# A constant triangle for VectorE's comparisons, read from PSUM instead of SBUF

### Which function is being tuned?

```python
edge_index = jnp.stack([src, dst])
h = jnp.maximum(_layernorm(x, axis=-1), 0.0)
x = x + _L0_gnn_ref(h, edge_attr_32, src, dst, ...)   # gated convolution, batch norms over the edges
h = jnp.maximum(_layernorm(x, axis=-1), 0.0)
x = x + _L1_gnn_ref(h, edge_index, ...)               # mean of the neighbours
h = jnp.maximum(_layernorm(x, axis=-1), 0.0)
x = x + _L2_gnn_ref(h, ..., src, dst)                 # three masked hops
h = jnp.maximum(_layernorm(x, axis=-1), 0.0)
x = x + _L3_gnn_ref(h, edge_index, edge_attr_32, ...) # two-layer messages, mean
```

### What was edited?

The triangle is copied once, before the loop, from its SBUF tile to two rows of a PSUM tile. These two rows (512 bytes a partition) lie in the tile's second bank, which only the transposes ahead of the loop have used. The 1568 comparisons read the copy as their second tensor. All other operations, among them the small integer steps, keep their tiles.

```diff
--- before.py
+++ after.py
@@ -504,6 +504,7 @@
         slot_ps = [ps(f"slot_ps{j}", [P, G, P]) for j in range(2)]
         row_ps = ps("row_ps", [P, 16, P], bf16)
         numbers = row_ps[:, 0, 0:2 * NBK].bitcast(fp32)
+        after = row_ps[:, 8:10, :].rearrange("p a n -> p (a n)").bitcast(fp32)
         pair_rows = nc.dram_tensor("place_pair_rows", [ROWS // G, G * P], fp32).ap()
         dst_rows = nc.dram_tensor("place_dst_rows", [ROWS // G, G * P], bf16).ap()
         e_came = [sem(f"e_came{j}") for j in range(2)]
@@ -671,7 +672,7 @@
                     dve.sem_inc(gate, 1)
                     for t in range(G):
                         last = nc.vector.scalar_tensor_tensor(out=same[:, t, :], in0=pair_row[:, i, t * P:(t + 1) * P],
-                                                              scalar=pair_now[:, half, t:t + 1], in1=m.after[:],
+                                                              scalar=pair_now[:, half, t:t + 1], in1=after,
                                                               op0=ALU.is_equal, op1=ALU.mult,
                                                               accum_out=rank[:, half * G + t:half * G + t + 1])
                     last.then_inc(ranked, 1)
@@ -686,6 +687,7 @@
                     s.mark(nc.vector.tensor_reduce(slot[:, half * G:(half + 1) * G, :], picked_v[:], AX.X, ALU.add))
                 dve.wait_ge(row_kept, 5)
                 dve.sem_inc(gate, 1)
+                o.mark(nc.vector.tensor_copy(after, m.after[:]))
                 o.then(nc.vector.tensor_copy(numbers, m.numbers[:]))
                 for g in range(3):
                     hots(slice(g * G, (g + 1) * G), g)
```

### What does the profiler show before the change?

One profiled execution on the slowest core, in us unless ns is written; L12 is line 12 of the kernel. 1 busy time (PEld: TensorE's weight loads), 2 busy tenths in 40 slices (PEclk: granted clock), 3 DMA queues, 4 the chain that ended last, 5 costly groups with the idle time before them and its releaser, 6 DMA issues. The chain is left out here.

```text
span 12880.7 us, 449864 instructions
## 1 busy us (share of the span) xinstructions
PE 8842.5 (69%) x151117; PEld 7783.2 (60%) x151118; DVE 8890.1 (69%) x22153; ACT 6373.8 (49%) x15346; POOL 4738.8 (37%) x4482
## 2 busy tenths in 40 slices
PE   6333333338888998996776787668876688765866
PEld 6333333238886767885666566657675576755865
DVE  6565555558889999995665675766757667677366
ACT  0111111118986768995204435865357653576410
POOL 2565655543330001110450361633616426154054
PEclk8555555559999999997657888569885698865966
DMA  5444443219998988995874888868888689886986
GB/s 199 145 140 138 144 138 97 65 45 338 346 345 239 258 236 284 322 313 227 279 231 178 277 237 288 255 194 281 238 283 257 184 290 242 277 262 184 375 271 186
DMA packets 1344021, 2990.35 MB, mean 232 GB/s; under 512 B 386314, under 2 KB 962884, under 8 KB 1318818
## 3 DMA queue, kind: packets, MB, share of 16 engines
q1 hardware_dynamic: 1002958, 2038.10, 46.3%
q0 software_dynamic: 296704, 823.09, 23.9%
q10 hardware_dynamic: 44116, 125.96, 3.4%
HBM read 1782.41 MB, written 1138.02 MB: 227 GB/s over the span
## 5 line engine op out<-in xcount | busy, mean ns | idle before, releaser
L544 POOL DMA_INDIRECT rows_s<-place_rec,place_index x1568 | 1525.1, 973 | 1077.7 <-DVEq L726 541.6
L619 PE MATMUL place_slot_ps<-place_runs,place_oh_turned 50*128 50x100 f32 x3136 | 733.0, 422 | 1246.0 <-DVE place_runs L658 823.3
L2336 POOL DMA_INDIRECT hop_x<-cols_all,hop_index x864 | 969.5, 1122 | 1352.8 <-ACT hop_index L2343 767.5
L619 PEld LDWEIGHTS place_slot_ps<-place_runs,place_oh_turned 50*128 50x128 f32 x3136 | 686.1, 327 | 1281.9 <-issue 1281.2
L2399 PE MATMUL hop_sums_ps<-hop_parts,hop_onehot 128*128 128x64 bf16 x18144 | 1044.9, 234 | 552.6 <-issue 445.9
L2352 ACT ACTIVATE hop_parts<-hop_x,mask 128x64 f32<-128x64 f32 x5184 | 1287.8, 334 | 192.0 <-issue 74.4
L2399 PEld LDWEIGHTS hop_sums_ps<-hop_parts,hop_onehot 128*128 128x128 bf16 x18144 | 927.9, 124 | 672.0 <-issue 661.5
L573 ACT COPY place_pair_now<-place_pair 128x8 f32 x196 | 38.7, 197 | 2036.5 <-issue 2015.2
L2139 POOL DMA_INDIRECT mask_cols<-cols_all,mask_index x432 | 666.8, 1544 | 458.7 <-ACT mask_index L2166 365.7
L1520 POOL DMA_DIRECT2D cm_onehot<-hot_d x288 | 152.1, 528 | 1777.2 <-POOLq L107 976.1
L2142 POOL DMA_INDIRECT mask_cols<-cols_all,mask_index x432 | 424.4, 982 | 1007.3 <-ACT mask_index L2166 882.4
(11 more groups left out here) (422 smaller groups left out, 29045.2 us busy)
## 6 DMA issues: line engine op xcount, KB each, us to landing
cols_all<-att_in_rows SPq DMA_DIRECT2D x216, 896.0 KB
mask_onehot<-hot_s SPq DMA_DIRECT2D x108, 1792.0 KB
cols_all<-hop_in_rows SPq DMA_DIRECT2D x216, 896.0 KB
hop_onehot<-hot_s SPq DMA_DIRECT2D x864, 224.0 KB
rows_all<-blank SPq DMA_DIRECT2D x72, 1808.0 KB
ct_u<-rows_all SPq DMA_DIRECT2D x288, 452.0 KB
cm_v<-rows_all SPq DMA_DIRECT2D x288, 448.0 KB
cm_onehot<-hot_d POOLq DMA_DIRECT2D x288, 448.0 KB
```

What stands on the lines that cost most here:

```text
L544: nc.gpsimd.indirect_dma_start(m.rows_s.rearrange("p n w -> (p n) w"), bass.IndirectOffsetOnAxis(index[:, j, t:t + 1], 0), rec[:, j, t, :] ...
L619: last = nc.tensor.matmul(slot_ps[b][:, t, 0:2 * NBK], oh_turned[:, b, t, :], runs[:, b, t, :], start=True, stop=True)
L2336: nc.gpsimd.indirect_dma_start(x[:, n, :, :].rearrange("p c f -> p (c f)"), None, table, bass.IndirectOffsetOnAxis(index[:, n:n + 1], 0)). ...
```

### What were the times without the change?

| | |
|---|---|
| time, median of 3 (us) | 11684.81 (11675.21 to 11686.82) |
| span of the profiled execution (us) | 12880.7 |
| mean granted TensorE clock | 0.758 |
| VectorE busy | 8890.1 us, 69% |
| GpSimd busy | 4738.8 us, 37% |
| TensorE busy | 8842.5 us, 69% |
| GpSimd, indirect stores of the placing stage (L544) | 1568, 1525.1 us |
| VectorE, rank comparisons (L673) | 1568, 454.7 us |

### Did it help?

The kernel needs nearly the same time, 0.19% less.

The changed kernel takes 11660.6 us (median of 20 runs, 11649.89 to 11676.66) against 11685.81 us for the kernel before in the same set of runs (20 runs, 11671.06 to 11699.87): 25.2 us less by the medians. The ratio on record, which is not simply that of the two medians, is 0.9981 (22 us) with a 95% interval of 0.9975 to 0.9987 (15 to 29 us). The prediction was 11662 us, in a range of 11610 to 11705.

A forecast was written before the change was run, and what follows sets the result against it. The prediction took GpSimd's indirect stores to bound the edge placing, closely ahead of VectorE. From 11684.8 us it took 22 us of a possible 28 us, with under 1 us for the added copy: 11662 us, range 11610 to 11705.

The forecast's parts named there:

- GpSimd bounds the stage: Edge placing: GpSimd's 1568 indirect stores, one every 1.26 us, looked like the bound, 20.2 us a pair of groups.
- the race between GpSimd and VectorE: Edge placing: VectorE's about 6.75 us a group plus integer work is a little under GpSimd's 20.2 us per pair.
- the comparisons keep their length with one tensor in PSUM: VectorE's 1568 comparisons in edge placing: PSUM shows no extra start cost, so the 341 ns should stay.
- The rival: VectorE's comparisons mixing SBUF and PSUM take some 60 ns longer, about half handed on: 11732 us; slower had chance 0.16.
- a store begun amid the comparisons is the one that pays: GpSimd's stores in edge placing: one beginning amid eight comparisons takes 1.07 us, its neighbours 0.96 and 0.95.
- The size: GpSimd's stores: 18 ns x 1568 = 28 us at most to win, of which 22 us was taken.
- the deduction: Edge placing: part of the 28 us is lost where GpSimd waits for VectorE anyway, leaving 22 us.

### Why was the prediction right?

The main cause: while VectorE ran comparisons with both tensors in SBUF, an indirect store of GpSimd that began then was held up, by 0.07 us on average: 333 of the 1568 stores, 23.0 us in all. GpSimd's stores set the pace of the placing stage, so these delays were paid in full. With the triangle in PSUM they are gone: a store begun amid the comparisons takes 961 ns like any other, the stores take 1506.5 us in sum instead of 1525.6, the stage from the first store to the last takes 2001.4 us instead of 2022.4, and the kernel 25.2 us less (11660.6 against 11685.81 us).

- That GpSimd bounds the stage: right, and more clearly than the prediction had it. It called the race between GpSimd and VectorE close, since GpSimd waited 541.6 us for VectorE in the trace at hand. That trace was of a stretched execution (12880.7 us against 11685 timed). In a second profile of the kernel before, of 11705.2 us, the same wait is 4.3 us, and VectorE waits 385.9 us for the feature loads that follow the stores. With one more comparison of 128x1024 a group of 8 columns, its second input in PSUM, VectorE worked 235 us more in the stage, and the changed kernel kept its ratio to the kernel before, 0.9983 against 0.9981.
- That the comparisons keep their length with one tensor in PSUM: right. They took 334 ns instead of 341 (339 in the second profile), and an added 128x1024 comparison 1202 ns with PSUM and 1205 with SBUF. The rival, by which a comparison that mixes SBUF and PSUM takes some 60 ns longer, didn't come. The ground for the forecast was weak, though: it set a multiplication with one tensor in PSUM beside a sum over a single SBUF tensor, two different operations. The 7 ns were worth at most 11 us on VectorE, which lie in its wait for features.
- That a store begun amid the comparisons is the one that pays: right. In the second profile of the kernel before, stores begun amid the comparisons took 1027 ns on average and the others 958. The same added comparison with both inputs in SBUF raised the mean store from 958 to 1019 ns and the time by 101.9 us over the one with its second input in PSUM. Single stores took 1.24 and 2.22 us instead of 0.96, and ended 0.83 us behind the end of VectorE's instruction. The Trainium skill has a rule of this kind ("SBUF — State Buffer", section Who interferes with whom): a VectorE instruction with two SBUF inputs contends with a GpSimd instruction that reads SBUF and not with one that only writes it; one with at most one such input outside the two-port modes does not. The stores' 1.07 us before and 0.96 us after agree with it. The same section also reports that a `tensor_tensor` was not seen to stall a DMA; here one with both inputs in SBUF lengthened an indirect store to 2.22 us, and the measurement decides.
- The size: in part luck. The prediction took the mean store's distance from an undisturbed one, 973 - 955 = 18 ns, times 1568 = 28 us, and took off some for waits on VectorE, to 22 us. The 955 was read from two stores in rounded numbers; the ordinary store before the change takes 958 ns, so 15 ns x 1568 = about 23 us was all that could be won. And the deduction had the wrong reason, as nothing shows as lost to waits on VectorE. The two errors cancel. Measured: 19.1 us of store time and 2.1 us of gaps between stores in the stage, 25.2 us by the medians of the timed runs, whose interval is about 15 to 29 us.

The 4 us between 25.2 and 21.2 lie within the interval. Part of them may belong to the profile of the kernel after, in which an ordinary store took 961 ns and not 958 (3 ns x 1568 = 5 us), for a reason that isn't shown: between the kernel before and the changed kernel with the added PSUM comparison, profiled on one chip, the stage differs by 25.3 us.

### What carries over to other kernels?

When GpSimd issues indirect transfers back to back, look in its timeline for transfers that are longer than their neighbours, and at what VectorE was doing when they began. If it reads two SBUF tensors, moving one operand (a constant, best) to a free stretch of PSUM costs VectorE nothing here, and pays if GpSimd is the one that sets the pace. Before waits between engines are believed, compare the profiled execution's span with the timed one: here the same wait was 541.6 us in an execution 10% too long, and 4.3 us in an ordinary one.

### What did the runs show of the hardware?

An indirect store of GpSimd is held up by a VectorE instruction with two SBUF inputs, and its delay goes with the length of that instruction and not with VectorE's work in total: comparisons of 0.27 us from start to start cost the stores shown that began amid them 0.10 us each, one of 1.21 us cost up to 1.35 us (a store of 2.31 us instead of 0.96), and 1.20 us more work a group with the second input in PSUM cost the stores nothing (mean 958 ns). A store is not safe because it began first: one of 2.22 us began 0.18 us ahead of VectorE's instruction of 1.21 us and still waited for its end, while that instruction kept its usual length.
